# Half of the columns of the down projection by Strassen's seven products, in an eight-core layer of pooled attention and a spiking feed-forward

**Trace summary.** The page is one execution under the profiler, slowest core; times in us unless marked ns, Lnnn a source line. Parts: engine busy times, 40 slices in busy tenths (PEclk is TensorE's granted clock), DMA queues, the critical chain, the costliest instruction groups (busy, mean ns, idle before and its releaser), DMA issues.

```text
span 1121.0 us, 24183 instructions; the slowest of 8 cores (1119.8 to 1121.0 us)
## 1 busy us (share of the span) xinstructions
PE 1097.3 (98%) x8392; PEld 707.6 (63%) x8392; DVE 609.7 (54%) x1080; ACT 300.9 (27%) x713; POOL 130.0 (12%) x164
## 2 busy tenths in 40 slices
PE   6999999999999999999999999999999999999998
PEld 4444466677777667767767667776555555556664
DVE  4460166775758443444445363444776677683645
ACT  2340022344343312222222222323322222222221
POOL 3556240211000000000000100000000000000000
PEclk8999999999999999999999999999999999999999
DMA  9999761675543546324556422104455555542011
GB/s 289 327 335 277 279 217 48 208 239 192 163 155 129 133 133 175 52 82 137 144 140 168 97 67 85 58 11 132 160 194 226 179 191 196 197 176 90 1 56 59
DMA packets 55335, 173.71 MB, mean 155 GB/s; under 512 B 6578, under 2 KB 6706, under 8 KB 54706
## 3 DMA queue, kind: packets, MB, share of 16 engines
q1 hardware_dynamic: 40320, 124.27, 34.9%
q0 software_dynamic: 9856, 30.94, 9.2%
q10 hardware_dynamic: 5042, 16.96, 3.9%
HBM read 135.97 MB, written 40.37 MB: 157 GB/s over the span
## 4 chain that ended last, share of the span: by engine, by line
PE 94%; DVE 3%; issue 1%; ACT 1%; DMA 0%; DVEq 0%; ACTq 0%; SPq 0%
PE PS L581 35%; PE PS L569 34%; PE PS L709 10%; PE PS L549 5%; PE PS L536 3%; PE PS L685 2%; PE PS L507 1%; PE PS L608 1%; PE PS L653 1%; DVE SMF L988 1%; PE PS L527 1%; DMA X<-x 0%; PE PS L589 0%; DVE XT L1004 0%; PE PS L666 0%
## 5 line engine op out<-in xcount | busy, mean ns | idle before, releaser
L569 PE MATMUL PS<-XNF,AB 128*128 128x256 bf16 x3584 | 464.1, 273 | 0.3 <-DVE RBH L1211 0.3
L581 PE MATMUL PS<-AB,RBH 128*128 128x512 bf16 x1792 | 459.4, 379 | 0.0
L569 PEld LDWEIGHTS PS<-XNF,AB 128*128 128x128 bf16 x3584 | 350.4, 98 | 135.0 <-issue 0.5
L1211 DVE TENSOR_TENSOR RBH<-PS,RBH 128x256 bf16<-128x256 f32 x448 | 189.4, 423 | 361.1 <-ACT RBH L946 358.1
L946 ACT ACTIVATE RBH<-PS 128x256 f32<-128x256 f32 x448 | 172.2, 384 | 653.3 <-PE PS L569 643.6
L581 PEld LDWEIGHTS PS<-AB,RBH 128*128 128x128 bf16 x1792 | 163.1, 97 | 128.2 <-issue 3.1
L1056 DVE SCALAR_TENSOR_TENSOR CNT<-YS,CNT 128x1024 bf16<-128x1024 f32 x104 | 126.6, 1217 | 0.0
L709 PE MATMUL PS<-HR 128*128 128x512 bf16 x512 | 120.6, 379 | 0.0
L709 PEld LDWEIGHTS PS<-HR 128*128 128x128 bf16 x512 | 50.1, 98 | 47.6
L432 POOL DMA_DIRECT2D cnt_scratch<-CNT x22 | 12.2, 553 | 449.2 <-DVE CNT L1056 449.2
L1158 DVE TENSOR_TENSOR HR<-PS,XS 128x512 f32<-128x512 f32 x60 | 41.3, 689 | 29.6 <-PE PS L709 29.6
(11 more groups left out here) (151 smaller groups left out, 630.3 us busy)
## 6 DMA issues: line engine op xcount, KB each, us to landing
X<-x SPq DMA_DIRECT2D x60, 512.0 KB, 4.6
AB<-Wfc SPq DMA_DIRECT2D x32, 512.0 KB, 11.4
out<-X POOLq DMA_DIRECT2D x30, 512.0 KB, 3.2
AB<-Wproj SPq DMA_DIRECT2D x26, 512.0 KB, 11.0
HR<-xn_scratch SPq DMA_DIRECT2D x16, 512.0 KB, 5.9
xtm_scratch<-XT ACTq DMA_DIRECT2D x13, 512.0 KB, 3.4
cnt_scratch<-CNT POOLq DMA_DIRECT2D x26, 256.0 KB, 3.2
HR<-cnt_scratch SPq DMA_DIRECT2D x26, 256.0 KB, 5.2
```

Source lines behind the costliest of these rows:

```text
L569: ins = pe.matmul(PS[4 + j % 2][:, 0:256], fc_cols(j, c), xnf(b)[:, c * 256:(c + 1) * 256], start=(c == 0), stop=(c == 7))
L581: ins = pe.matmul(PS[2 * t + nh][:], h2[:, t * 128:(t + 1) * 128], AB2[:, j * 1024 + nh * 512:j * 1024 + (nh + 1) * 512], start=(j == 0), ...
L1211: ve.tensor_mul(h2_slot(g), PS[4 + j % 2][:, 0:256], rr).then_inc(sem["sqr"], 1)
```

**Starting point.**

| what | value |
|---|---|
| time, median of 3 runs | 1124.47 us (1123.68 to 1125.24) |
| the profiled execution's own time | 1122.56 us |
| its span on the slowest core | 1121.0 us |
| PE busy | 1097.3 us (98%) |
| PE busy between 230 and 1000 us | 767.3 of 770 us |
| DVE busy / ACT busy / POOL busy | 609.7 / 300.9 / 130.0 us |
| DVE busy between 900 and 1000 us | 75.6 us |
| POOL cast of 1024 elements per partition | 1047 ns |
| DVE threshold comparison, 1024 elements (`SCALAR_TENSOR_TENSOR`) | 1217 ns |
| data moved | 173.71 MB, mean 155 GB/s; up to 335 GB/s in one of 40 slices |
| mean granted TensorE clock, share of full speed | 0.994 on this core |

**Reference program.**

```python
def _L0_attn_ref(hidden_states, Wq, bq, Wqa, bqa, Wk, bk, Wka, bka, Wt, bt):
    ...
    mixed_q = hidden_states @ Wq + bq
    mixed_k = hidden_states @ Wk + bk
    q_score = (mixed_q @ Wqa + bqa) * scale
    q_w = jax.nn.softmax(q_score, axis=1)
    pooled_q = jnp.einsum('bsh,bshd->bhd', q_w, mixed_q.reshape(b, s, h, dh))
    ...
    mixed_qk = mixed_k * pooled_q
    k_score = (mixed_qk @ Wka + bka) * scale
    k_w = jax.nn.softmax(k_score, axis=1)
    pooled_k = jnp.einsum('bsh,bshd->bhd', k_w, mixed_qk.reshape(b, s, h, dh))
    wv = pooled_k[:, None, :, :] * mixed_q.reshape(b, s, h, dh)
    ...
    return wv @ Wt + bt + mixed_q

def _L0_ffn_ref(x, W_fc, W_proj):
    ...
    h = jnp.square(jax.nn.relu(jnp.einsum('bsd,fd->bsf', x, W_fc)))
    y = jnp.einsum('bsf,df->bsd', h, W_proj)

    def step(mem, _):
        reset = jax.lax.stop_gradient(spike_fn(mem - THRESHOLD))
        mem_new = BETA * mem + y - reset * THRESHOLD
        spk = spike_fn(mem_new - THRESHOLD)
        return (mem_new, spk)
    ...
    return jnp.sum(spks, axis=0) / NUM_STEPS

xn = _layernorm(x, axis=-1)
s = _L0_attn_ref(xn, ...)
g = _silu(_L0_ffn_ref(xn, ...))
x = x + s * g
```

**Patch.** Chunks of h go in pairs (16 slots to a block, 224 slots in all). For columns 0 to 511 of y, the 2 x 2 blocks (two token tiles, two chunks, two groups of 256 columns) are multiplied by Strassen's seven products of 256 columns, summed over the block in four banks; the seven sums are joined into y once a block, by ScalarE copies and seven VectorE additions. The sums of h that the products need are made by GpSimd in each slot (`combos`), those of the weights once by VectorE (`fold`). Columns 512 to 1023 stay plain, in two banks. h and all side work share the two banks left, in turn. Relu writes one buffer, and the square reads it alone. The last stage is no longer mixed in: M and the 64 half tiles of `final` come behind the last product, with weights' memory taken over for 16 tiles of x and counts and 6 blocks of xn; for every third token tile the bias is added by a TensorE matmul of one row instead of on VectorE. Counts are stored in one byte, and `count_sum` is gone. Attention weights are read with a cast by GpSimd's transfers instead of through a staging buffer.

```diff
+        def by_pe(t):
+
+            return t % 3 == 1
...
+            def hmm(n):
+                b = 2 + n // 16
+                if n % 16 == 0:
                     if b < 4:
                         pe.wait_ge(sem["xcp"], b - 1)
                     else:
                         pe.wait_ge(sem[f"lf{b % 2}"], 16 * (b // 2 - 1))
-                if g >= G0 + 2:
-                    pe.wait_ge(sem["sqr"], g - NJ - 1)
+                hb_free(HBN["h", n])
+                for half in range(2):
+                    for c in range(CH):
+                        ins = pe.matmul(hbk(("h", n))[:, half * 256:(half + 1) * 256], fc_cols(2 * (n % 16) + half, c),
+                                        xnf(b)[:, c * 256:(c + 1) * 256], start=(c == 0), stop=(c == 7))
+                ins.then_inc(sem["hb"], 1)
+
+            def product(n, m, lhs, rhs):
+                b, p = 2 + n // 16, n % 16
+                if p == 0:
+                    if b == 2:
+                        pe.wait_ge(sem["yev_a"], 4)
+                        pe.wait_ge(sem["yev_d"], 4)
+                    elif m in (1, 2, 5):
+                        pe.wait_ge(sem["ya"], 6 * (b - 3) + {1: 2, 2: 2, 5: 4}[m])
...
+                        pe.wait_ge(sem["yd"], 7 * (b - 3) + {3: 4, 4: 4, 7: 6, 6: 6}[m])
+                ins = pe.matmul(ACC[m], lhs, rhs, start=(p == 0 and m in (1, 5, 3, 7)),
+                                stop=(p == 15 and m in (2, 5, 4, 6)))
+                if p == 15:
+                    ins.then_inc(sem["mfin"], 1)
...
+            def plain(n, k):
+                b, p = 2 + n // 16, n % 16
+                h = hr(n)
+                for t in range(2):
+                    if p == 0 and k == 0 and b > 2:
+                        pe.wait_ge(sem["ya"], 6 * (b - 3) + 5 + t)
+                    ins = pe.matmul(YP[t][:], h[:, k * 256 + t * 128:k * 256 + (t + 1) * 128], wplain(p, k),
+                                    start=(p == 0 and k == 0), stop=(p == 15 and k == 1))
+                    if p == 15 and k == 1:
+                        ins.then_inc(sem["mfin"], 1)
+                if p < 15 and k == 1:
+                    ins.then_inc(sem["ymm"], 1)
...
+            def products_a(n):
+                b, p = 2 + n // 16, n % 16
+                pe.wait_ge(sem["cmb"], 3 * n + 3)
+                if b == 2:
+                    pe.wait_ge(sem["fold"], 4 * (p + 1))
+                h, g = hr(n), gr(n)
+                product(n, 1, g[:, 0:128], wblk(p, 4))
+                product(n, 2, g[:, 256:384], wblk(p, 0))
+                product(n, 5, g[:, 128:256], wblk(p, 3))
+                plain(n, 0)
...
+            def products_b(n):
+                p = n % 16
+                h, g = hr(n), gr(n)
+                product(n, 3, h[:, 0:128], wblk(p, 1))
+                product(n, 4, h[:, 384:512], wblk(p, 2))
+                product(n, 7, g[:, 512:640], wblk(p, 6))
+                product(n, 6, g[:, 384:512], wblk(p, 5))
+                plain(n, 1)
...
+            def combos(n):
+
+                if n >= 4:
+                    po.wait_ge(*named(y_done(n - 4)))
+                po.wait_ge(sem["sq"], n + 1)
+                h, g = hr(n), gr(n)
+                h4 = h.rearrange("p (k t) -> p k t", k=4)
+                po.tensor_tensor(g[:, 128:384], h[:, 0:256], h[:, 256:512], ALU.add).then_inc(sem["cmb"], 1)
+                po.tensor_tensor(g[:, 0:128], h[:, 0:128], h[:, 384:512], ALU.add).then_inc(sem["cmb"], 1)
+                po.tensor_tensor(g[:, 384:640].rearrange("p (k t) -> p k t", k=2), h4[:, 1:3, :], h4[:, 0:4:3, :],
+                                 ALU.subtract).then_inc(sem["cmb"], 1)
...
+            def relu(n):
+                ac.wait_ge(sem["hb"], h_read(n))
+                if n >= 1:
+                    ac.wait_ge(sem["sq"], n)
+                ac.activation(RB, hbk(("h", n)), AF.Relu).then_inc(sem["ha"], 1)
...
+            def acc_copy(b):
+                ac.wait_ge(sem["spk"], 10 * b)
+                if b > 2:
+                    ac.wait_ge(sem["yd"], 7 * (b - 2))
+                ac.wait_ge(sem["mfin"], 9 * (b - 2) + 2)
+                ac.copy(T1, ACC[1]).then_inc(sem["ya"], 1)
+                ac.copy(YS[:, 1024:1280], ACC[2]).then_inc(sem["ya"], 1)
+                ac.wait_ge(sem["mfin"], 9 * (b - 2) + 3)
+                ac.copy(YS[:, 256:512], ACC[5]).then_inc(sem["ya"], 1)
+                ac.activation(YS[:, 0:256], ACC[5], AF.Copy, scale=-1.0).then_inc(sem["ya"], 1)
+                for t in range(2):
+                    ac.wait_ge(sem["mfin"], 9 * (b - 2) + 8 + t)
+                    ac.copy(YS[:, t * 1024 + 512:t * 1024 + 1024], YP[t][:]).then_inc(sem["ya"], 1)
 
...
+            def fold(p):
+
+                ve.wait_ge(sem["ymm"], 2 * p + 2)
+                w = wpair(p)
+                ve.tensor_tensor(AB2[:, p * PAIR + 2304:p * PAIR + 2816].rearrange("p (k n) -> p k n", k=2),
+                                 w[:, :, 0:256], w[:, :, 256:512], ALU.add).then_inc(sem["fold"], 1)
+                ve.tensor_tensor(wblk(p, 4), wblk(p, 0), wblk(p, 3), ALU.add).then_inc(sem["fold"], 1)
+                ve.wait_ge(sem["fold"], 4 * p + 1)
+                ve.tensor_tensor(wblk(p, 1), wblk(p, 1), wblk(p, 3), ALU.subtract).then_inc(sem["fold"], 1)
+                ve.tensor_tensor(wblk(p, 2), wblk(p, 2), wblk(p, 0), ALU.subtract).then_inc(sem["fold"], 1)
...
+            def square(n):
+                if n >= 4:
+                    ve.wait_ge(*named(y_done(n - 4)))
+                else:
+                    ve.wait_ge(sem["ymm"], NJ)
+                ve.wait_ge(*named(evac_of(HBN["h", n])))
+                ve.tensor_mul(hr(n), RB, RB).then_inc(sem["sq"], 1)
...
+            def acc_add(b, i):
+                y11, y12, y21, y22 = (YS[:, o:o + 256] for o in (0, 256, 1024, 1280))
+                f, y, a = 9 * (b - 2), 7 * (b - 2), 6 * (b - 2)
+                if i == 0:
+                    ve.wait_ge(sem["spk"], 10 * b)
+                    ve.wait_ge(sem["mfin"], f + 5)
+                    ve.wait_ge(sem["ya"], a + 2)
+                    ins = ve.tensor_tensor(y22, ACC[3], y21, ALU.subtract)
+                elif i == 1:
+                    ve.wait_ge(sem["ya"], a + 3)
...
+                    ins = ve.tensor_tensor(y22, ACC[6], y22, ALU.add)
+                else:
+                    ve.wait_ge(sem["yd"], y + 6)
+                    y4 = YS[:].rearrange("p (q n) -> p q n", q=8)[:, 0:6:5, :]
+                    ins = ve.tensor_tensor(y4, y4, T1.unsqueeze(1).to_broadcast([128, 2, 256]), ALU.add)
+                ins.then_inc(sem["yd"], 1)
...
+            def m_unit(u):
+                e2, i = u // CH, u % CH
+                if u == 0:
+                    pe.wait_ge(*named(evac_of(HBN["mbias", 0, 0])))
+                    pe.wait_ge(*named(evac_of(HBN["h", NP - 1])))
+                    pe.wait_ge(sem["lwq"], 128)
+                elif 2 <= u < 4:
+                    pe.wait_ge(sem["ya"], 6 * (NB2 - 1) + (2, 4)[u - 2])
+                elif u >= 4:
+                    pe.wait_ge(sem["mev"], u - 3)
+                pk = pkw_half(e2).rearrange("p (b f e) -> p f b e", b=2, f=CH)
+                for fc in range(CH):
+                    ins = pe.matmul(MB[u % 4][:], wqt(fc)[:, i * 128:(i + 1) * 128], pk[:, fc],
+                                    start=(fc == 0), stop=(fc == 7))
...
+                if by_pe(t):
+                    pe.matmul(FB[k % 4][:], ONES[0:1, :], CROW[:, nh * 512:(nh + 1) * 512], start=True, stop=False)
...
+            for n in range(NP):
+                p = n % 16
+                hmm(n)
+                if n == 0:
...
+                    products_b(n - 2)
+                elif n > 1:
+                    products_a(n - 2)
+                    for key in sides(n):
+                        side(key)
+                    products_b(n - 2)
+            products_a(NP - 2)
+            m_bias()
+            products_b(NP - 2)
+            products_a(NP - 1)
+            products_b(NP - 1)
+            for u in range(NU):
+                if u == 8:
                     bias_row()
-                if g in FINAL_AT:
-                    final(FINAL_AT[g])
...
-                    ymm(g - LAG)
-            for g in range(NG - LAG, NG):
-                ymm(g)
-            final(60)
-            final(61)
-            final(62)
-            count_sum(30)
-            count_sum(31)
-            final(63)
+                m_unit(u)
+            for k in range(2 * NT):
+                final(k)
 
...
+            def final_half(k):
                 t, nh = k // 2, k % 2
...
+                if by_pe(t):
+                    ve.wait_ge(sem["fsilu"], t + 1)
+                    ve.tensor_mul(g, FB[k % 4][:], g).then_inc(sem["fmul"], 1)
+                else:
+                    if sums(k) > 2:
+                        ve.wait_ge(sem["fmul"], k - 1)
+                    ve.tensor_add(FT[:, half], FB[k % 4][:], CB[:, half]).then_inc(sem["fsum"], 1)
```

(290 more changed lines are left out.)

1024 lines of the change are left out of this document (397 added, 627 removed).

**Effect.** Run time went up by 2.1%.

The changed kernel takes 1148.26 us (median of four; before beside it 1124.24 us): 1.0206 times the time before, 95% interval 1.0186 to 1.0226, so about 2% slower. The profiled execution spans 1146.2 us on its slowest core, against 1121.0 us.

What follows compares the result with a forecast made beforehand. TensorE was taken to bound the kernel nearly everywhere, with VectorE some 5 us behind it in the last stage. The sum was 1124.5 - 22 + 9 + 1 = about 1112 us, range 1100 to 1128.

Steps and rivals of the forecast that it cites:

- 22 us saved: Products over 224 slots: fewer TensorE columns were to take away about 22 us.
- 9 us given back by TensorE: Emptying accumulators at 13 block ends, 6 us, plus softmax denominator as 32 small matmuls with other side work, 3 us.
- a last stage in which gain and loss nearly cancel: Last stage and tail: VectorE ending some 5 us behind TensorE against a tail falling from 9 to about 4 us.
- The saving in a slot: Products of a pair of chunks: 1.72 us was to become 1.62 us, about 22 us over 224 slots.
- each block end costs half a microsecond, 6 us in all: At each of 13 block ends, emptying seven accumulators before the next block's products costs half a microsecond, 6 us.
- strongest way to end slower: VectorE's block-end work holds up square, relu buffer and shared banks by 2 us or more in many slots: 1132 us.
- GpSimd's sums of h: GpSimd's sums in each slot were expected to fit into the slot's 3.4 us.
- VectorE's 120 us: Last stage: about 4.3 us per tile with its own bias addition, 2.7 for a third of tiles, some 120 us.
- TensorE's 115 us: Last stage: 64 x 8 matmuls at 0.215 us plus 4.7 us for 22 bias matmuls, 115 us.
- The tail: End of the kernel: VectorE ends some 5 us behind TensorE, then about 4 us follow, where 9 us did before.

**Why the prediction was wrong.**

The forecast was 1112 us: 22 us saved, 9 us given back by TensorE, and a last stage in which gain and loss nearly cancel. The kernel took about 1148 us against 1124.

- **The saving in a slot was right.** Fewer columns were to bring a pair of chunks from 1.72 to 1.62 us of products. A slot without side work (one pair of chunks) lasted 3.37 us in the changed kernel, 1.74 for the hidden layer and 1.62 for the products. Over 224 slots that is the 22 us of the forecast. TensorE's whole busy time fell by 9.9 us only (1097.3 to 1087.4), in part because each matmul that adds a bias in the last stage cost twice its price (below).
- **The step that failed is "each block end costs half a microsecond, 6 us in all", with nothing put down for waits in the queues of VectorE and ScalarE while the layer norm of later token blocks runs beside the products.** Those waits are the main cause of the slowdown. Between 200 and 500 us TensorE stood idle for 23.1 of 300 us, in stretches of up to 4.49 us, and after the longest the granted clock averaged 0.65 over 7 us. VectorE waited about 3.4 us at each block's end there for the last products, with statistics and normalisation queued behind; ScalarE waited for the statistics, with the relu queued behind. Moving the block-end sums (ScalarE's copies and VectorE's additions) one slot later took 10.6 us off, moving the reciprocal deviation (ScalarE's part of the layer norm) behind the next relu took 15.0 off, and both together 24.5: 1123.3 us, the whole of what the change had lost. Nothing else was altered, and the work was the same. The forecast had named VectorE's work at block ends as its strongest way to end slower (by holding up the square, the one relu buffer and the banks, 1132 us) and gave it too little weight. What TensorE waited for was not the square but the normalised tile and the relu. The forecast overlooked ScalarE's half, which was the larger. The Trainium skill, page "Perfetto Trace Analysis", section "Tensor Engine Instruction (MATMUL, LD_WEIGHTS)", states that VectorE and ScalarE take their instructions in strict order. The timelines agree: VectorE's statistics, whose x had landed 18 us before, stood behind a wait of 3.29 us, and ScalarE's relu behind one of 3.25 us.
- **With the queues in order the kernel is still 11 us above the forecast.** With both moves TensorE is busy for 12.9 us less than before the change (1084.4 against 1097.3) but idle for 15.4 us more (39.1 against 23.7), so the idle time eats the saving up. Of the idle time 9.8 us lie behind its last matmul, where before 4.6 did, and 5.5 are waits for normalised tiles that the moves left.
- **Outside the layer norm the block end was close to the forecast**: in each of the last three blocks one slot lasted 4.03 in place of 3.37 us, 0.66 us where 0.5 was forecast.
- **GpSimd's sums of h fitted**, as forecast: their three operations took 0.66, 0.41 and 0.66 us at their shortest, in a slot of 3.4 us; TensorE waited for them 3.7 us in all.
- **The last stage was sized nearly right, by VectorE's 120 us; TensorE's 115 us were too low.** The stage lasted 122.4 us. A bias row (the matmul of one row that adds the bias for every third tile) was put at the price of any matmul of 512 columns, 0.215 us, and cost 0.43, so the 22 rows took 9.5 us in place of 4.7, and TensorE too was full, at 11.2 us for three tiles. With ten more rows the kernel became 3.2 us slower.
- **The tail was wrong, and two of its errors offset each other by luck.** VectorE was to end 5 us behind TensorE, with about 4 us to follow. It ended 2.4 us behind, as the bias rows kept TensorE longer, and 7.3 us followed (2.4 before the change), because GpSimd's closing drain of 5.85 us began only when its last store had landed. That makes 9.7 us from TensorE's last matmul to the end, where 9 were forecast. With the last stores and the wait for them given to SyncE, beside the two moves, the kernel took 1118.5 us, 4.7 us less. That is 0.9951 of the time before: the change is worth something once its queues are in order, though less than the 12 us forecast.

**What to carry to other kernels.**

Where TensorE sets the time, cost each neighbour's queue as a sequence, not as a load: here VectorE, busy for 58% of the stretch, and ScalarE, busy for 31%, still cost the kernel 24.5 us, because an operation that had to wait stood in front of one that TensorE needed. Put a wait that ends late behind the work that is ready, on every engine of the loop. When a last stage is rebuilt, look which engine closes last, and let the one with a long drain finish its queue early.

**What the runs showed of the hardware that was not expected.**

- GpSimd's closing drain lasts 5.85 us in the changed kernel, 6.10 with the stores moved and 6.59 in the kernel before; TensorE's weight-load queue has one of 4.1 us, SyncE's takes 7 ns. Moving GpSimd's took 4.7 us off the time. The Trainium skill, page "VectorE: DVE Perf Modes", section "The DRAIN you can't avoid", puts the drains that the runtime adds before and after a program at about 12 ns on all five engines. The drains timed here stand at a line of the program, so they need not be the same ones, and only SyncE's is as short.
- A matmul of one row (contraction of 1) with 512 columns adds 0.43 us between matmuls of 128 rows, which step at 0.2155 us.
- GpSimd's first addition of 256 bf16 elements per partition in a slot took 0.66 us at its shortest and 1.09 us in the median, its subtraction of the same size 0.67 us in the median, and its addition of 128 elements 0.42 us. Why the first is slower is not shown.
